# A gated cross-attention block with a butterfly feed-forward: the first stacks by quarters, ScalarE's share of two stagings, and normalisations placed a quarter earlier

## The chip, the cores and the metric

The kernel runs on one NeuronCore of a Trainium2 chip. Its engines are TensorE (PE; its weight loads are shown as PEld), VectorE (DVE), ScalarE (ACT), GpSimd (POOL) and SyncE (SP), which here only issues DMAs. The metric is the device time of one execution in microseconds (us).

## The reference

Four batches, 512 rows of x (width 256) each, 1024 rows of context. Inputs and outputs are float32.

```python
def layernorm(x): return (x - mean(x)) / sqrt(var(x) + 1e-5)      # over the last axis
# x (4,512,256), ctx (4,1024,256)
q = (layernorm(x) @ Wq.T + bq)    # 16 heads of 16
k = ctx @ Wk.T + bk;  v = ctx @ Wv.T + bv
scores = einsum('bhtd,bhsd->bhts', q, k) * 16 ** -0.5
scores = where(s > t, finfo.min, scores)          # causal: only the first 512 rows of ctx can count
scores = where(padding_mask, finfo.min, scores)
x = x + tanh(g_xattn) * (softmax(scores) @ v @ Wo.T + bo)
h = layernorm(x) @ W_exp + b_exp                  # 256 -> 1024
h = butterfly(h, up_weights)                      # 10 stages over 1024, 2x2 mixes of pairs i, i ^ 2**stage
h = gelu(h + up_bias)                             # exact gelu
h = butterfly(h, down_weights)
x = x + tanh(g_ffn) * (h @ W_con + b_con + down_bias)
```

## The kernel before

**Tiling.** Batches are numbered from 0. A batch is worked on in four quarters of four heads; n = 0 to 15 counts the quarters over the four batches. Activations lie as 128-row tiles (four for a batch), their transposes as [128 of the width, 512 rows]. Both butterflies are folded into the feed-forward weights on the chip: the low stages are multiplied as 128x128 matrices on TensorE, the three top stages (which pair whole 128-row blocks) are mixed block by block on VectorE. After this a feed-forward layer is two plain matrix products, with weights `Wu` (up) and `Wd` (down).

**Scores in bfloat16 parts.** Queries and keys are split into three bfloat16 parts each (`qp`, `kp`) and laid on top of each other in a *stack* (`Qs`, `Ks`), six products of parts (`TERMS`) beside each other on the contraction axis. So a score block is one matmul. The stacks are built by DMA from `kp` and `qp`: 12 DMAs of 128 KB for each half of eight heads, issued by SP, and one row of constants. There are two stack buffers in turn (`b % 2`).

**The order.** The function `plan` writes one list of steps (name, batch, number). Every engine walks through this same list and does its own part of each step, so the order within each engine is that of the list and an engine that has to wait holds up all its later steps. `weave` merges lists in proportion to the figures in `COST`. `LAG` and `LEAD` say how many score blocks of the next quarter stand ahead of the `MR` step and how many are made early. The steps that matter here:

- LX, LV, XN, XT: statistics of x (VectorE; bn_stats, bn_aggr), the root of the variance (ScalarE) and its inverse (VectorE), the normalised x in tile `xn` (VectorE), its transposes (TensorE), for the attention. YN, YT: the same ahead of the feed-forward. LV numbers at or above the batch count mean the statistics for it.
- CT transposes the context; KP, QP project keys and queries for half of the heads (ScalarE rounds the first part and adds the bias, VectorE makes the second and third through `rest`); VP makes the values. STK issues the stack DMAs of a half. KA, KB add up keys.
- SM: a score block for the row maxima, which VectorE reduces (L836, the tile `rowmax`). MX, MR: the maxima of a quarter are transposed, split in three parts (`mparts`) and put into the stack by three small DMAs (L460).
- ST: transposed scores, exponential on ScalarE (L679) and the causal cut on GpSimd; PV: product with the values; NM: their division by the sums; OT, OP: transposes and output projection; BASE: bias addition; F1, F2: the feed-forward products.
- SEL, SELB, DTR, UB, DST: the low butterfly stages in matrix form, on TensorE with steps of VectorE and GpSimd; EW, FT: transposes of W_exp. UST (L960 to L964): a pair of the 12 that mix the expanded up weight `upY`, which lies in the memory of x of batches 2 and 3 (named X in the trace); UT transposes it to `Wu`. DSD (L896 to L900): a pair of the four that mix `Wd`; DB: the low stages of the down weight.
- XL: loads x of batches 2 and 3, after UT has freed that memory. ROWS (L752 to L754): additions and scalings of the bias rows. LATE: on SP, loads that aren't needed first.

PSUM: two banks take all the miscellaneous products in turn (`ps_misc`), two hold transposed scores, three hold score blocks for maxima.

UST on VectorE does four operations to a pair:

```python
dve.tensor_scalar(ta, upY[:, a, :], w[:, 0:1], None, ALU.mult)
link(dve.tensor_scalar(tb, upY[:, a, :], w[:, 2:3], None, ALU.mult))
dve.scalar_tensor_tensor(out=upY[:, a, :], in0=upY[:, c, :], scalar=w[:, 1:2], in1=ta, ...)
link(dve.scalar_tensor_tensor(out=upY[:, c, :], in0=upY[:, c, :], scalar=w[:, 3:4], in1=tb, ...))
```

## Time and profile before

| | us |
|---|---|
| median of 3 runs (lowest, highest) | 525.8 (524.45, 527.95) |
| the profiled execution: its time, its span | 525.16, 523.0 |
| TensorE busy, share of the span | 406.4, 78% |
| VectorE busy | 295.6, 57% |
| ScalarE busy | 192.6, 37% |
| GpSimd busy | 164.8, 32% |
| mean granted clock of TensorE | 0.856 |

Busy time is that of instructions with work; matmuls overlap, and a busy TensorE may run at half its clock. The span is from the first to the last record of one execution. In rows, L numbers are lines of the kernel before, "[4.83 <-DVE stack L952]" means that the engine was idle 4.83 us ahead of the row and that a result of VectorE's line L952 ended it. The granted clock is a share of the full 2.4 GHz; its lower level is 1.2 GHz. The trace has two records (x2) for each float32 matmul and transpose of the program.

### The profile page before, as it was taken

The page shows a single profiled execution, that of the slowest core. Times are in us where ns is not written, and L with a number is a line of the kernel's source. Part 1 is how long each engine was busy: PE and PEld are TensorE (multiplying, and loading weights), DVE is VectorE, ACT ScalarE, POOL GpSimd, SP SyncE. Part 2 cuts the span into 40 slices and gives each one's busy share as a digit, 9 for nine tenths or more (in the row PEclk, how much of TensorE's full clock was granted, in tenths as well). Part 3 has the DMA queues.
Part 4 walks back from the last instruction along what each step waited for, and adds up shares of the span by engine and source line. Part 5 has one row for each costly group of instructions (what it writes and reads, how often), then busy time and mean ns, then how long its engine had stood idle before and what let it go on. Part 6 is the DMA issues. An engine that isn't in the chain of part 4 may idle for free. (4 is left out here: it accounts for less than half of the span.)

```text
span 523.0 us, 6475 instructions
## 1 busy us (share of the span) xinstructions
PE 406.4 (78%) x2012; PEld 233.0 (45%) x2012; DVE 295.6 (57%) x1014; ACT 192.6 (37%) x316; POOL 164.8 (32%) x289
## 2 busy tenths in 40 slices
PE   3838679696636495959899859698999799697797
PEld 2435343363213363524356645243576334265356
DVE  4404965758999746965446468754656943204101
ACT  2400142242214263425653333266533566332230
POOL 8418413735754110233312102333211611120200
PEclk9957658599566787989899969899999899899699
DMA  9799905500901200286500004772000000000001
GB/s 251 87 185 251 156 7 75 90 1 3 115 8 42 82 1 0 57 108 82 83 0 22 22 0 60 104 92 33 10 22 13 2 1 2 12 11 20 1 0 40
DMA packets 30109, 28.11 MB, mean 54 GB/s; under 512 B 6386, under 2 KB 29368, under 8 KB 29948
## 3 DMA queue, kind: packets, MB, share of 16 engines
q1 hardware_dynamic: 28892, 26.60, 30.0%
q0 software_dynamic: 640, 0.59, 0.7%
q10 hardware_dynamic: 544, 0.52, 0.4%
q8 instruction: 16, 0.26, 0.2%
q14 instruction: 17, 0.14, 0.1%
HBM read 12.62 MB, written 2.10 MB: 28 GB/s over the span
## 5 line engine op out<-in xcount | busy, mean ns | idle before, releaser
L836 DVE CUSTOM_DVE_ANT_0 ps_sm<-ps_sm,tri 128x384 f32<-128x384 f32 (+3 forms) x256 | 120.4, 515 | 64.1 <-PE ps_sm L1118 62.7
L582 POOL TENSOR_SCALAR_AFFINE_SELECT probs<-probs 128x256 f32<-128x256 f32 (+1 forms) x160 | 63.1, 398 | 280.9 <-ACT probs L679 278.2
L679 ACT ACTIVATE probs<-ps_st 128x512 f32<-128x512 f32 x160 | 90.2, 596 | 103.7 <-PE ps_st L1142 102.6
L1142 PE MATMUL ps_st<-stack 100*128 100x512 bf16 (+3 forms) x256 | 65.7, 337 | 22.3 <-DMA stack<-mparts 14.8
L1118 PE MATMUL ps_sm<-stack 97*128 97x384 bf16 (+3 forms) x256 | 67.4, 330 | 9.1 <-DVE rowmax L836 9.1
L1189 PE MATMUL ps_misc<-xnT,Wu 128*128 128x512 f32 x128 | 60.5, 620 | 3.6 <-ACT hT L696 2.9
L1199 PE MATMUL ps_misc<-Wd,hT 128*128 128x256 f32 x256 | 58.0, 382 | 1.0 <-ACT hT L696 0.8
L1199 PEld LDWEIGHTS ps_misc<-Wd,hT 128*128 128x128 f32 x256 | 48.3, 191 | 9.3 <-ACT hT L696 1.7
L1162 PE MATMUL ps_oacc<-probs,Vs 128*32 128x256 f32 (+3 forms) x512 | 48.6, 477 | 0.2
L919 DVE TENSOR_TENSOR ob<-ps_misc,X 128x256 f32<-128x256 f32 x16 | 6.8, 425 | 70.1 <-PE ps_misc L1199 70.1
L1142 PEld LDWEIGHTS ps_st<-stack 100*128 100x128 bf16 x256 | 25.5, 108 | 46.1 <-DMA stack<-mparts 16.6
L1118 PEld LDWEIGHTS ps_sm<-stack 97*128 97x128 bf16 x256 | 23.0, 103 | 50.0 <-DVE rowmax L836 23.5
L1189 PEld LDWEIGHTS ps_misc<-xnT,Wu 128*128 128x128 f32 x128 | 24.5, 199 | 35.3 <-issue 34.1
L836 DVE DVE_READ_ACCUMULATOR2_ANT rowmax<- 128x1 f32 x256 | 36.1, 141 | 0.0
L987 PE MATMUL ps_misc<-ident,xn 128*128 128x128 f32 x64 | 13.9, 389 | 24.0 <-DVE xn L776 24.0
L696 ACT ACTIVATE hT<-ps_misc,cols 128x512 f32<-128x512 f32 x32 | 21.3, 686 | 22.6 <-PE ps_misc L1189 22.5
L1023 PE MATMUL ps_misc<-WT,ctxT 128*128 128x256 f32 x64 | 17.7, 430 | 9.8 <-DVE stack L937 9.8
L1012 PE MATMUL ps_misc<-xnT,WT 128*128 128x512 f32 x32 | 19.1, 727 | 8.0 <-DVE rest L786 8.0
L987 PEld LDWEIGHTS ps_misc<-ident,xn 128*128 128x128 f32 x64 | 11.3, 202 | 26.4 <-DVE xn L776 26.4
L1162 PEld LDWEIGHTS ps_oacc<-probs,Vs 128*32 128x32 f32 x512 | 12.3, 114 | 22.5 <-issue 19.5
L664 ACT ACTIVATE kp<-ps_misc,cols 128x512 bf16<-128x512 f32 x8 | 5.5, 687 | 44.9 <-PE ps_misc L1012 32.1
L1023 PEld LDWEIGHTS ps_misc<-WT,ctxT 128*128 128x128 f32 x64 | 13.7, 218 | 12.9 <-DVE stack L937 9.9
(143 smaller groups left out, 556.0 us busy)
## 6 DMA issues: line engine op xcount, KB each, us to landing
stack<-kp SPq DMA_DIRECT2D x48, 128.0 KB
stack<-qp SPq DMA_DIRECT2D x48, 128.0 KB
ctxA<-in_ctx_dram SPq DMA_DIRECT2D x8, 512.0 KB, 7.0
X<-in_x_dram SPq DMA_DIRECT2D x4, 512.0 KB, 5.0
out_dram<-ob SPq DMA_DIRECT2D x16, 128.0 KB, 1.7
Wu<-in_L_ffn_W_exp_dram SPq DMA_DIRECT2D x1, 1024.0 KB, 8.8
Wd<-in_L_ffn_W_con_dram SPq DMA_DIRECT2D x1, 1024.0 KB, 10.4
stack<-mparts SPq DMA_DIRECT2D x48, 4.0 KB, 1.7
```

The source lines that it names most:

```text
L582: pool.affine_select(out=v, in_=v, compare_op=ALU.is_ge, fill=0.0, base=0, pattern=[[0, nblk], [1, P]], channel_multiplier=-1).then_inc(ma ...
L679: act.activation(probs[:, T * (n % P_RING):T * (n % P_RING) + T], ST[n % ST_RING][:, :], ACT.Exp, scale=SCALE).then_inc(exp_done, 1)
L696: drain(act.activation(hT[:, i, :], bank("F1", b, i, 0)[:, :], ACT.Gelu, bias=hb[:, i:i + 1]), "F1", b, i, 0)
L836: ins = dve.tensor_tensor_reduce(out=SM[n % SM_RING][:, at:at + w], in0=SM[n % SM_RING][:, at:at + w], in1=tri[:, T - w:T], scale=1.0, sca ...
L987: ins = pe.transpose(dst[:, P * n:P * n + P], src, ident[:, :])
L1012: ins = pe.matmul(dst[:, :], WT[:, w, c, P * i:P * i + P], src[:, c, :], start=(c == 0), stop=(c == KC - 1))
L1023: ins = pe.matmul(dst[:, D * u:D * u + D], ctxT[:, c, P * kt:P * kt + P], WT[:, 2, c, :], start=(c == 0), stop=(c == KC - 1))
L1118: ins = pe.matmul(SM[n % SM_RING][:, at:at + w], Qs[b % 2][0:KROWS + 1, hh, P * qt:P * qt + P], Ks[b % 2][0:KROWS + 1, hh, 0:w], start=Tru ...
L1142: ins = pe.matmul(ST[n % ST_RING][:, at:at + w], Ks[b % 2][0:KROWS + 4, h, P * kt:P * kt + P], Qs[b % 2][0:KROWS + 4, h, P * kt:T], start= ...
L1162: ins = pe.matmul(OACC[32 * j:32 * j + 32, P * kt:T], Vs[b % 2][:, kt, 4 * g + j, :], probs[:, at:at + T - P * kt], start=(kt == 0), stop= ...
L1189: ins = pe.matmul(dst[:, :], Wu[:, c, P * i:P * i + P], xnT[:, c, :], start=(c == 0), stop=(c == KC - 1))
L1199: ins = pe.matmul(dst[:, 0:D], hT[:, n, P * i:P * i + P], Wd[:, n, :], start=(n == 0), stop=(n == NI - 1))
```

## The change

In the list of steps and in what the steps do:

1. **Start.** The first context tile is loaded ahead of x. K's first half is projected before the query's weights are transposed and before XN. For this first half the weights get a copy of their own in a quarter-wise order (`WTfirst`), with four more small bias loads on GpSimd. The first half's stacks are loaded in two quarters of four heads (24 DMAs of 64 KB in place of 12 of 128 KB, with a semaphore for each quarter, so the first score blocks wait for the first 12 and the constants' rows only). ROWS, the second half's projections and its STK go behind MR 0 0; the loads of `stage79` go from LATE to ROWS on SP, and x of batch 1 goes first in LATE.
2. **Roots.** `mv1`, `r1`, `mv2`, `r2` replace `mv` and `rstd`: each batch's statistics keep a place of their own. The roots of batches 2 and 3 are made together.
3. **Scalings on ScalarE.** New steps USA (24 scalings) and DSA (8) make the two scaled tiles of a pair on ScalarE, in a buffer `scaled` of four slots; UST and DSD keep the two updates on VectorE. USA stands one pair ahead of UST. Semaphores in both directions (`up_scaled`, `up_mixed`) hold them together.
4. **Places.** DTR and UB go from the first quarter into the second. DSD goes from the end of the fourth quarter into the fifth, DB into the sixth.
5. **Normalisations ahead.** LX 2, LX 3, LV 2 and XN 2 stand at the end of the fourth quarter, behind XL; XN 3 at the end of the sixth. XT and CT then open a batch's first quarter, and KP, QP and STK stand ahead of the previous batch's OT and OP. So does STK on SP ahead of that quarter's MR.
6. **End.** In the last batch's quarters one F2 of batch 2 stands instead of two; one follows the last PV, and two stand between YN and YT.
7. `LAG` 2 to 3, `LEAD` 5 to 6, `COST` of UST 4 to 2.

```diff
-LAG = 2
+LAG = 3
...
-LEAD = 5
+LEAD = 6
...
-    order = [("LX", 0, 0), ("LV", 0, 0), ("WT", 0, 1), ("PADB", 0, 0), ("CT", 0, 0), ("WT", 0, 0),
-             ("XN", 0, 0), ("XT", 0, 0), ("KP", 0, 0), ("QP", 0, 0), ("STK", 0, 0), ("KA", 0, 0),
-             ("PAD", 0, 0), ("GATE", 0, 0)]
-    order += steps("EW", 0, 4) + [("FT", 0, 0), ("WT", 0, 2), ("WT", 0, 3), ("ROWS", 0, 0),
-                                  ("LATE", 0, 0)]
-    order += sel[:2] + [("KB", 0, 0)] + steps("VP", 0, 2)
-    order += weave(scores_for_max(0), [("KP", 0, 1), ("QP", 0, 1), ("STK", 0, 1)] + sel[2:4] +
-                   dst[:6])
+    order = [("WT", 0, 1), ("CT", 0, 0), ("PADB", 0, 0), ("LX", 0, 0), ("LV", 0, 0), ("KP", 0, 0),
+             ("WT", 0, 0), ("XN", 0, 0), ("XT", 0, 0), ("QP", 0, 0), ("STK", 0, 0), ("KA", 0, 0),
+             ("PAD", 0, 0), ("GATE", 0, 0), ("LATE", 0, 0), ("WT", 0, 2)]
+    order += steps("EW", 0, 4) + [("FT", 0, 0), ("WT", 0, 3)] + steps("VP", 0, 2) + sel[:1]
+    order += weave(scores_for_max(0), sel[1:3])
     ahead = scores_for_max(1)
-    order += [("MX", 0, 0)] + ahead[:LAG] + [("MR", 0, 0), ("LX", 1, 0), ("LV", 1, 0)]
-    order += ahead[LAG:LEAD] + sel[4:5] + [("XN", 1, 0)]
+    order += [("MX", 0, 0)] + ahead[:LAG] + [("MR", 0, 0), ("KP", 0, 1), ("QP", 0, 1), ("KB", 0, 0),
+                                             ("STK", 0, 1), ("ROWS", 0, 0), ("LX", 1, 0), ("LV", 1, 0)]
+    order += weave(ahead[LAG:LEAD], sel[3:5] + [("XN", 1, 0)])
 
...
+    n_up = 3 * NI // 2
+    ust = [s for i in range(n_up + 1) for s in ([("USA", 0, i)] if i < n_up else []) +
+           ([("UST", 0, i - 1)] if i else [])]
+    dsd = [s for i in range(NI // 2 + 1) for s in ([("DSA", 0, i)] if i < NI // 2 else []) +
+           ([("DSD", 0, i - 1)] if i else [])]
     ub = steps("UB", 0, NI)
     fill[0] = ([("XT", 1, 0), ("CT", 1, 0), ("KP", 1, 0), ("QP", 1, 0), ("STK", 1, 0)] + sel[5:] +
+               [("KA", 1, 0), ("CM", 0, 0), ("SELB", LOW - 1, 0), ("SELB", LOW - 1, 1)])
+    fill[1] = (weave(steps("DTR", 0, 2) + ub, [("VM", 0, 0), ("C1", 0, 0)] + steps("VP", 1, 2)) +
+               [("KP", 1, 1), ("QP", 1, 1)] + [("MP", 0, 0)] + ust[:6])
+    fill[2] = [("STK", 1, 1)] + ust[6:] + [("KB", 1, 0)] + steps("BASE", 0, NT)
+    fill[3] = (steps("UT", 0, 4) + [("XL", 2, 0), ("XL", 3, 0), ("CM", 1, 0), ("VM", 1, 0)] +
+               [("LX", 2, 0), ("LX", 3, 0), ("LV", 2, 0), ("XN", 2, 0)])
+    fill[0] = weave(fill[0], dst[:6])
+    fill[1] = weave(fill[1], dst[6:11])
+    fill[2] = weave(fill[2], dst[11:])
...
-        first[n] = f2
-        fill[n] = [("OT", p, 0)] + steps("OP", p, NT)
+        out = [("OT", p, 0)] + steps("OP", p, NT)
         if more:
-            fill[n] += [("LX", x, 0), ("LV", x, 0), ("MP", b, 0), ("XN", x, 0), ("XT", x, 0),
-                        ("CT", x, 0), ("YN", p, 0), ("KP", x, 0), ("QP", x, 0), ("STK", x, 0)]
-            fill[n + 1] = ([("KA", x, 0)] + steps("VP", x, 2) + steps("BASE", b, NT) +
-                           [("KP", x, 1), ("QP", x, 1), ("YT", p, 0)])
+            first[n] = [("XT", x, 0), ("CT", x, 0)] + f2
+            fill[n] = ([("KP", x, 0), ("QP", x, 0), ("STK", x, 0)] + out +
+                       [("LV", p + 3, 0), ("YN", p, 0), ("MP", b, 0), ("KA", x, 0)] +
+                       (dsd if b == 1 else []))
+            fill[n + 1] = (steps("VP", x, 2) + steps("BASE", b, NT) +
+                           (steps("DB", 0, 4) if b == 1 else []) +
+                           [("KP", x, 1), ("QP", x, 1), ("YT", p, 0), ("XN", x + 1, 0)][:3 + (x + 1 < NB)])
...
-            fill[n] += [("LV", x, 0), ("MP", b, 0), ("YN", p, 0)] + steps("BASE", b, NT)
+            first[n] = f2
+            fill[n] = out + [("LV", p + 3, 0), ("MP", b, 0), ("YN", p, 0)] + steps("BASE", b, NT)
             fill[n + 1] = [("YT", p, 0), f1[:NI // 2], f1[NI // 2:]]
-            fill[n + 2] = steps("F2", p, NT)[:1]
-            fill[n + 3] = steps("F2", p, NT)[1:2]
+            fill[n + 3] = steps("F2", p, NT)[:1]
...
-    f2 = steps("F2", p - 1, NT)[NT // 2:]
-    order += [("PV", p, 3 * HG - 1), f2[0], ("NM", p, HG - 1), f2[1], ("OT", p, 0)]
-    order += steps("OP", p, NT) + [("LV", p + 2, 0), ("YN", p, 0), ("YT", p, 0)]
+    f2 = steps("F2", p - 1, NT)[1:]
+    order += [("PV", p, 3 * HG - 1), f2[0], ("NM", p, HG - 1), ("OT", p, 0)]
+    order += steps("OP", p, NT) + [("LV", p + 3, 0), ("YN", p, 0)] + f2[1:] + [("YT", p, 0)]
...
+        def wait_stack(eng, b, q):
+
+
+            if b == 0 and q < 2:
+                eng.wait_ge(stack_loaded[b][q], 16 * (2 * len(TERMS) + 3 * (q == 0)))
+            else:
+                eng.wait_ge(stack_loaded[b][2 * (q // 2)],
+                            16 * (2 * len(TERMS) + 1 + (2 if b < 2 else 0)))
...
+            load_ctx(0, 0, ctx_loaded[0])
             load_x(0)
-            load_ctx(0, 0, ctx_loaded[0])
...
                 elif name == "LATE":
+                    load_x(1)
                     load("wcon", Wd[:, :, :], W_con.rearrange("(t p) d -> p t d", p=P))
-                    load_x(1)
+                elif name == "ROWS":
                     load_wtop(0)
...
+
+                    sides = ((Ks[b % 2], kp, k_split, 1), (Qs[b % 2], qp, q_split, 0))
+                    for q in range(2 if b == 0 and i == 0 else 1):
+                        for dst, parts, split, side in sides:
+                            sp.wait_ge(split, 2 * b + i + 1)
+                            for r, t in enumerate(TERMS):
+                                if b == 0 and i == 0:
+                                    sp.dma_start(dst[HD * r:HD * (r + 1), 4 * q:4 * q + 4, :],
+                                                 parts[64 * q:64 * q + 64, t[side], :]).then_inc(
+                                                     stack_loaded[0][q], 16)
+                                else:
+                                    sp.dma_start(dst[HD * r:HD * (r + 1), heads, :],
+                                                 parts[:, t[side], :]).then_inc(done, 16)
...
+                elif name == "USA":
+
+                    if i == 0:
+                        act.wait_ge(loaded["stage79"], 16 * 2 * (STAGES - LOW))
+                        act.wait_ge(chain_ready, 2)
+                        wait_drained(act, "UB", 0, NI - 1, 0)
+                    a, c, w = up_pair(i)
+                    if i >= PAIRS:
+                        act.wait_ge(up_mixed, max(mixed_before(i), i - 3))
+                    for u in range(2):
+                        ins = act.activation(scaled[:, i % 4, u, :], upY[:, a, :], ACT.Copy,
+                                             scale=w[:, 2 * u:2 * u + 1])
+                    ins.then_inc(up_scaled, 1)
...
+                    a, c, w = up_pair(i)
+                    dve.wait_ge(up_scaled, i + 1)
+                    dve.scalar_tensor_tensor(out=upY[:, a, :], in0=upY[:, c, :], scalar=w[:, 1:2],
+                                             in1=scaled[:, i % 4, 0, :], op0=ALU.mult, op1=ALU.add)
+                    dve.scalar_tensor_tensor(out=upY[:, c, :], in0=upY[:, c, :], scalar=w[:, 3:4],
+                                             in1=scaled[:, i % 4, 1, :], op0=ALU.mult,
+                                             op1=ALU.add).then_inc(up_mixed, 1)
+                    dve.wait_ge(up_mixed, i + 1)
...
                     w, src, key = (0, xnT, "XT") if name == "QP" else (1, ctxT, "CT")
-                    if b == 0:
+                    n = 2 * b + i
+                    if n == 0:
+                        pe.wait_ge(first_ready, 2 - w)
+                    elif b == 0:
                         wait_drained(pe, "WT", 0, w, 0)
                     wait_drained(pe, key, b, 0, KC - 1)
                     dst = take(name, b, i, 0)
                     for c in range(KC):
-                        ins = pe.matmul(dst[:, :], WT[:, w, c, P * i:P * i + P], src[:, c, :],
+                        weights = WT[:, w, c, P * i:P * i + P] if n else WTfirst[:, w, c, :]
+                        ins = pe.matmul(dst[:, :], weights, src[:, c, :],
```

What the change moves on three engines follows as rows of their programs, in program order, a row being a line number (each kernel's own), the operation, and the tiles written and read.

VectorE at the first maxima, before. `WT<-ps_misc,tg` is the scaled output weight, `rows` and `ob` are bias rows, `stack<-ps_misc` is the multipliers' copy of the weight path (L937), `Vs` are values, `ps_sm,rowmax` a score block's maximum.

```order
L746 TENSOR_SCALAR WT<-ps_misc,tg 128x512
L752 TENSOR_TENSOR rows<-rows,ob 128x256
L753 TENSOR_SCALAR rows<-rows,tg 128x256
L754 TENSOR_SCALAR rows<-rows,tg 128x256
L937 COPY stack<-ps_misc 128x16 x2
L941 TENSOR_TENSOR stack<-ps_misc,stack 128x32 x2
L805 TENSOR_TENSOR Vs<-ps_misc,rows 128x16x16 x4
L836 ISA ps_sm,rowmax<-ps_sm,tri 128x512
```

VectorE at the same place, after.

```order
L891 COPY cols<-ps_misc 128x16
L826 TENSOR_SCALAR WT<-ps_misc,tg 128x512
L885 TENSOR_TENSOR Vs<-ps_misc,rows 128x16x16 x4
L1014 COPY stack<-ps_misc 128x16 x2
L916 ISA ps_sm,rowmax<-ps_sm,tri 128x512
L916 ISA rowmax 128x1
```

The three steps on `rows` are gone from here (they follow the first MR), and the value tiles' step L885 now stands ahead of the copies L1014.

VectorE from the last row maxima of the fourth quarter, before: `small<-ps_misc` are CM and VM, `Wd<-Wd,stage` is the first of the down staging's four pairs.

```order
L836 ISA ps_sm,rowmax<-ps_sm,tri 128x384
L836 ISA rowmax 128x1
L816 COPY small<-ps_misc 128x2
L820 TENSOR_TENSOR small<-ps_misc,cols 128x2
L896 TENSOR_SCALAR up_tmp<-Wd,stage 128x256
L897 TENSOR_SCALAR up_tmp<-Wd,stage 128x256
L898 SCALAR_TENSOR_TENSOR Wd<-Wd,stage,up_tmp 128x256
L900 SCALAR_TENSOR_TENSOR Wd<-Wd,stage,up_tmp 128x256
```

VectorE there, after: `lnst` and `mv` are the statistics of x, `r` the inverse roots.

```order
L896 COPY small<-ps_misc 128x2
L900 TENSOR_TENSOR small<-ps_misc,cols 128x2
L801 BN_STATS lnst<-X 128x6 x4
L804 BN_AGGR mv<-lnst 128x2 x4
L801 BN_STATS lnst<-X 128x6 x4
L804 BN_AGGR mv<-lnst 128x2 x4
L916 ISA ps_sm,rowmax<-ps_sm,tri 128x512
L916 ISA rowmax 128x1
L817 TENSOR_SCALAR r<-mv 128x8
L791 RECIPROCAL r<-r 128x8
L792 TENSOR_TENSOR r<-r 128x8
L793 TENSOR_TENSOR r<-r 128x8
```

The four pairs of the down staging are gone, and the statistics of batches 2 and 3 and the roots of both stand in their place, with one score block between.

SP from the third quarter's last maxima row into the fifth quarter, before: `X` are x of batches 2 and 3, `kp` and `qp` the stack DMAs of batch 2's first half, `mparts` a maxima row.

```order
L460 DMA stack<-mparts 1x16x128 x3
L374 DMA X<-in_x_dram 128x4x256 x2
L460 DMA stack<-mparts 1x16x128 x3
L444 DMA stack<-rowsrc 1x8x512
L450 DMA stack<-kp 16x8x512 x6
L454 DMA stack<-qp 16x8x512 x6
L378 DMA ctxA<-in_ctx_dram 128x4x256
L460 DMA stack<-mparts 1x16x128 x3
```

SP there, after.

```order
L506 DMA stack<-mparts 1x16x128 x3
L414 DMA X<-in_x_dram 128x4x256 x2
L485 DMA stack<-rowsrc 1x8x512
L500 DMA stack<-kp 16x8x512 x6
L500 DMA stack<-qp 16x8x512 x6
L506 DMA stack<-mparts 1x16x128 x3
L418 DMA ctxA<-in_ctx_dram 128x4x256
L506 DMA stack<-mparts 1x16x128 x3
```

A maxima row (`mparts x3`) that stood ahead of the 13 stack DMAs now stands behind them.

TensorE from the last PV on, before: `Wd,hT` is F2 (8 matmuls each), `ident` a transpose, `WT,On` OP, `xnT,Wu` F1.

```order
L1162 MATMUL ps_oacc<-probs,Vs 32x256 x4
L1199 MATMUL ps_misc<-Wd,hT 128x256 x8
L987 MATMUL ps_misc<-ident,oT 128x128 x4
L1199 MATMUL ps_misc<-Wd,hT 128x256 x8
L987 MATMUL ps_misc<-ident,On 128x128 x8
L1179 MATMUL ps_misc<-WT,On 128x256 x8
L987 MATMUL ps_misc<-ident,xn 128x128 x8
L1189 MATMUL ps_misc<-xnT,Wu 128x512 x16
L1199 MATMUL ps_misc<-Wd,hT 128x256 x32
```

TensorE there, after.

```order
L1239 MATMUL ps_oacc<-probs,Vs 32x256 x4
L1276 MATMUL ps_misc<-Wd,hT 128x256 x8
L1060 MATMUL ps_misc<-ident,oT 128x128 x4
L1060 MATMUL ps_misc<-ident,On 128x128 x8
L1256 MATMUL ps_misc<-WT,On 128x256 x8
L1276 MATMUL ps_misc<-Wd,hT 128x256 x16
L1060 MATMUL ps_misc<-ident,xn 128x128 x8
L1266 MATMUL ps_misc<-xnT,Wu 128x512 x16
L1276 MATMUL ps_misc<-Wd,hT 128x256 x32
```

One F2 is left between the last PV and the transposes of `On`, and two stand between OP and the transposes of `xn`.

## Rows read from the trace of the kernel before

**Rows 1.** The page, part 1: busy us, share of the span, instructions

```profile
PE 406.4 (78%) x2012; PEld 233.0 (45%) x2012; DVE 295.6 (57%) x1014; ACT 192.6 (37%) x316; POOL 164.8 (32%) x289
```

**Rows 2.** Stretches: length, busy PE PEld DVE ACT POOL, PEclk, DMA share, GB/s

```profile
127.00:162.30 35.30, 15.89 (x74) 5.30 (x72) 34.26 (x99) 7.33 (x13) 21.56 (x33) 0.61 0.43 62
228.00:230.00 2.00, 0.28 (x1) 0.09 (x1) 0.41 (x4) 0.00 (x0) 0.00 (x0) 1.00 1.15 129
230.00:232.00 2.00, 0.00 (x0) 0.00 (x0) 0.00 (x0) 0.41 (x1) 0.00 (x0) 0.66 0.89 223
240.00:300.00 60.00, 55.86 (x316) 32.86 (x310) 29.45 (x124) 29.45 (x46) 14.64 (x34) 0.97 0.28 45
```

**Rows 3.** Timeline of the start: start us, us, instruction, [idle before <-releaser]

```profile
18.69 0.69 ACT L664 ACTIVATE kp<-ps_misc,cols 128x512 bf16<-128x512 f32 x1 [3.15 <-PE ps_misc L1012]
...
38.80 0.53 DVE L752 TENSOR_TENSOR rows<-rows,ob 128x256 f32<-128x256 f32 x1 [10.36 <-DMA ob<-in_L_ffn_down_bias_dram]
...
41.08 6.29 PE L1023 MATMUL ps_misc<-WT,ctxT 128*128 128x256 f32 x16 [9.77 <-DVE stack L937]
...
47.20 0.38 PE L1118 MATMUL ps_sm<-stack 97*128 97x512 bf16 x1
```

**Rows 4.** Timeline of TensorE at DTR's transposes

```profile
100.51 1.12 PE L987 MATMUL ps_misc<-ident,stack 128*128 128x128 f32 x4 [4.83 <-DVE stack L952]
```

**Rows 5.** Timeline at the fourth and fifth quarters

```profile
174.03 1.13 SPq L374 DMA_DIRECT2D X<-in_x_dram  x2
...
181.91 2.08 PE L1097 MATMUL ps_misc<-Wd,hT 128*128 128x256 f32 x4 [5.48 <-DVE Wd L900]
...
199.13 1.40 DVE L723 BATCH_NORM_STATS2 lnst<-X 128x6 f32<-128x256 f32 x4
...
205.76 1.97 PE L987 MATMUL ps_misc<-ident,xn 128*128 128x128 f32 x8 [6.09 <-DVE xn L776]
```

**Rows 6.** Timeline at the second projections of batches 2 and 3

```profile
216.10 1.26 SPq L450 DMA_DIRECT2D stack<-kp  x2
...
231.59 0.69 ACT L664 ACTIVATE kp<-ps_misc,cols 128x512 bf16<-128x512 f32 x1 [6.80 <-DMA stack<-qp]
...
233.21 3.75 PE L1012 MATMUL ps_misc<-xnT,WT 128*128 128x512 f32 x4 [4.42 <-DVE rest L786]
...
336.80 3.47 PE L1012 MATMUL ps_misc<-xnT,WT 128*128 128x512 f32 x4 [3.57 <-DVE rest L786]
```

**Rows 7.** Timeline of TensorE behind the last PV

```profile
467.59 3.72 PE L1199 MATMUL ps_misc<-Wd,hT 128*128 128x256 f32 x16
...
477.46 3.72 PE L1179 MATMUL ps_misc<-WT,On 128*128 128x256 f32 x16 [0.68 <-ACT On L653]
...
486.29 1.97 PE L987 MATMUL ps_misc<-ident,xn 128*128 128x128 f32 x8 [5.10 <-DVE xn L776]
...
488.93 16.52 PE L1189 MATMUL ps_misc<-xnT,Wu 128*128 128x512 f32 x32 [0.68 <-ACT xnT L653]
```

**Rows 8.** Lines of VectorE, 127 to 162.3 us: count | busy us, mean ns | idle

```profile
L962 DVE SCALAR_TENSOR_TENSOR X<-X,stage,up_tmp 128x257 f32<-128x257 f32 x12 | 6.7, 558 | 0.4
L961 DVE TENSOR_SCALAR up_tmp<-X,stage 128x257 f32<-128x257 f32 x12 | 5.8, 483 | 0.0
L960 DVE TENSOR_SCALAR up_tmp<-X,stage 128x257 f32<-128x257 f32 x12 | 4.4, 370 | 0.0
```

**Rows 9.** Lines of ScalarE over the span, shapes kept apart

```profile
L629 ACT COPY X<-ps_misc 128x257 f32<-128x257 f32 x8 | 3.0, 374 | 2.4 <-PE ps_misc L1090 2.2
...
L638 ACT ACTIVATE Wd<-ps_misc,tg 128x512 f32<-128x512 f32 x4 | 2.8, 690 | 8.4 <-PE ps_misc L1097 8.4
```

**Rows 10.** Tile X, 170 to 200 us: the DMAs of L374

```profile
DMA to landing us min/median/max: 3.8/4.2/4.6
```

**Rows 11.** The page, part 5: count | busy us, mean ns | idle, releaser

```profile
L836 DVE CUSTOM_DVE_ANT_0 ps_sm<-ps_sm,tri 128x384 f32<-128x384 f32 (+3 forms) x256 | 120.4, 515 | 64.1 <-PE ps_sm L1118 62.7
...
L1189 PE MATMUL ps_misc<-xnT,Wu 128*128 128x512 f32 x128 | 60.5, 620 | 3.6 <-ACT hT L696 2.9
```

168 lines of the change are left out of this document (89 added, 79 removed).

## The prediction

> **What bounds the kernel now.** I read the page's shares first: TensorE is busy 406.4 of 523.0 us [rows 1], so its idle time and its slow clock have to be explained, and 117 us are the most there is to win. Next I cut the span into stretches [rows 2]. From 240 to 300 TensorE is busy 55.9 of 60 us at a granted clock of 0.97: there it is the bound, and work taken off other engines brings nothing. From 127 to 162.3 it is the other way round: VectorE is busy 34.3 of 35.3 us, TensorE 15.9, at a clock of 0.61. Elsewhere there are single stalls, which the timeline of TensorE names. 9.8 us at 41.1, because the multipliers' copy L937 stands behind the row additions L752, which wait 10.4 us for a bias row [rows 3]. 4.8 us at 100.5 for L952 [rows 4]. 5.5 us at 181.9 for the down staging on VectorE and 6.1 us at 205.8 for batch 2's normalised tile [rows 5]; batch 3 has the same 6.1 us again. 4.4 and 3.6 us where the second projection of batches 2 and 3 waits through VectorE and ScalarE for the first half's stack DMAs [rows 6]. At the end 5.1 us ahead of the last batch's transposes [rows 7]. An idle time is paid again in clock: the projection at 233.2 takes 3.75 us and that at 336.8 3.47, where 4 such matmuls at the higher level take about 1.9 (half of it).
>
> **The sum** is made against the profiled execution, 525.2 us (span 523.0 and 2.2 around it), 0.6 under the median of 525.8.
>
> *Start.* The wait for the bias row leaves TensorE's way: ROWS is behind the first maxima. But queries come later. K's bias now needs the last of eight small loads of GpSimd instead of four, and on VectorE K's three splitting steps stand ahead of XN. K's rounding, now at 18.7 [rows 3], goes to about 15.6, XN to 18 and the end of the query split to 28.5, 5 us later than now. What TensorE does after that (weight transposes, values, one selection product) brings the first score block to about 40, not 47.2: 7 us. After it VectorE counts, up to batch 1's transposes; it gets the 2.0 us of ROWS, one more score block (about 1 us) and a round trip for the second projection (1.5 us). 3 us are left. Bounds: 7 if that work finds gaps, -2 if the biases land late. SP issues 24 half-size DMAs instead of 12, 7 us more at 0.6 each (two of them take 1.13 [rows 5]); what stands behind them (rows, W_con, batch 1's x) is needed only after 50. With the queue full stack bytes flow at 129 GB/s [rows 2], so the first quarter's 0.77 MB takes 6 us and is in by 34: hidden. If it were not, it costs at most the 6.
>
> *DTR.* Its two transposes stand behind one more PV, a score block and ST: 2 of the 4.8 us [rows 4], bounds 0 and 4.8.
>
> *Up staging.* VectorE loses L960 and L961, 4.4 + 5.8 = 10.2 us where it is the bound [rows 8]. ScalarE gets 24 scalings. No row shows one from on-chip memory with a column as scale: a copy of this shape out of PSUM is 0.374 us, one with such a scale at twice the columns 0.690 [rows 9]. I take 0.48, nearer the first since its columns are these: 11.5 us on an engine busy 7.3 of the 35.3 [rows 2]. A pair is then 0.96 us for ScalarE and 1.1 for VectorE (L962, 0.558, twice [rows 8]); ScalarE keeps ahead, up to three pairs. At 0.69 a pair is 1.4 and ScalarE leads: 3.5 us less. Its exponentials wait behind scalings up to 1 us. I take 8 us, bounds 4 and 10.
> No trace of before has this operation. The Trainium skill (ScalarE: Activation LUTs, What ACT_TABLE_LOAD costs) has 186 ns and 0.833 ns an element with 93 ns more for a column operand, 93 ns of it overlapped back to back. That gives an estimate of 0.40 to 0.49 us a scaling; by it the sum would be the same.
>
> *Fourth to fifth quarter, batch 2.* The down staging leaves this place, 5.5; XN 2 is ahead of the fifth quarter, 6.1 [rows 5]; KP 2 0 and its DMAs come some 10 us earlier, so the second projection no longer waits, 4.4 [rows 6], with 1.2 for a row maximum beside it; and 3.8 of slow clock at projection and DB. Together 21. Two new waits come in.
> First, LX 2 needs x, whose DMA can't start before the last UT. Today it is issued at 174.0 and the second piece lands at most 4.6 us after its issue, about 179.3 [rows 5, 10]. VectorE needs 6.6 us from the first statistics (199.1) to TensorE's first transpose (205.8) [rows 5], and a score block lies between: 177.9 + 6.6 + 0.9 = 185.4. TensorE ran dry at 176.4 (181.9 less 5.5), has only a score block and an ST more, and idles 8 us. ScalarE's exponentials queue behind this square root too, VectorE's maxima behind LX 2.
> Second, SP issues the 13 DMAs of STK ahead of MR 1 1. From the first issue (216.1) to ScalarE's release (231.6) they take 15.5 us [rows 6], bytes-bound. The first issue comes 5 us after KP 2 0 starts, so the maxima row lands 21 us after it, while TensorE's work up to the ST that needs it is about 16 us (two projections 4, OP 3.7 [rows 7], transposes, PV and score blocks 8). 5 to 6 us, and 2 of slow clock after the two. That rests on the row waiting for the bytes ahead: the context load, issued right behind the stack DMAs, raised the rate from 129 to 223 GB/s only at 230 [rows 2]. The Trainium skill (DMA: Bandwidth & Descriptors, Queues, rings and completion order) says that each DMA engine consumes descriptors in ring order, while a later one may finish before an earlier one. By its first half the wait stands; by its second the row would pass, and the gain of batch 2 would be 10.
> 21 - 8 - 6 - 2 = 5. Bounds 0 (waits of 10 and 8) and 12.
>
> *Batch 3.* XN 3 needs no load and lies a quarter ahead: 6.1, 3.6 [rows 6], 1.2, and 3.5 of slow clock: 14.4. The second wait costs 3.5 here (two F2, 7 us, stand ahead of KP 3 0, and LV and YN slow what follows) and 1.5 of clock. Gain 9, bounds 5 and 14.
>
> *End.* One F2 (3.72 [rows 7]) less ahead of the last PV: 3 us, the rest being under waits for ScalarE. From the last PV to F1, now 21.3 us (467.6 to 488.9) [rows 7]: one F2 goes, 3.7; the transposes of On then wait 1.2 for NM; OP is followed by two F2, 7.4, in place of the 5.1 idle; transposes at full clock save 0.9. Net 1.1. F1's 32 matmuls take 16.52 [rows 7], against 15.1 as the mean over the kernel (60.5 / 4 [rows 11]), itself with slow starts: 2.4 back. Together 6.5, rounded to 7, bounds 4 and 9.
>
> Sum: 3 + 2 + 8 + 5 + 9 + 7 = 34. 525.2 - 34 = **491**. LAG and LEAD shift row maxima by a block: nothing, since the maxima row still waits for the same DMA.
>
> **The rivals.**
> *The stalls are paid, the savings only in part* (chance 0.25). Up staging gives 4, start and DTR 0; the new waits are 10 and 7 us, so batch 2 gives 21 - 10 - 7 - 2 = 2; batch 3 gives 6, the end 5: 17, about 508. For it: from 127 to 162.3 GpSimd, busy 21.6 us [rows 2], shares the time with VectorE, and the change packs more into the first three quarters. Against: TensorE has 19 us of slack there.
> *Maxima rows pass the stack bytes* (0.15). The second wait shrinks to SP's issue time; batch 2 gives 6 more, batch 3 3.5, the clock 2: about 480. Against it stands the rate that rose only at 230.
> *ScalarE and VectorE go in lock-step* (0.04), the one that ends slower. If VectorE waits for each scaling and ScalarE for each update, a pair costs 0.96 + 1.1, two hand-overs of up to 0.68 (what TensorE waits for a copy of ScalarE [rows 7]), a row maximum (0.52 [rows 11]) and two exponentials (0.69 each, as the other 512-column activation [rows 9]): 5.3 us, against 2.0 today (0.37 + 0.48 + 1.1). Everything else gives 26, so it is slower from 26/12 = 2.2 us more a pair; at 3.3 more it is 40 - 26 = 14: about 539. Against: four slots, and few updates need a scaling less than two behind.
> *Nothing measurable* (0.05): waits as in the first rival, and the up staging bound by ScalarE at 1.4 us a pair with VectorE's maxima behind it: 520 to 530.
>
> **Numbers.** Forecast 0.51, its own range 484 to 500. A measurement of this kernel can tell about 1% from no change. Faster by over 1% (under 520.5) 0.92, within 0.05, slower 0.03 (the lock-step where it is complete). Range: from just under the second rival, 479, to just over the first, 509.
>
> **What would show it.** First score block near 40. From first to last pair of the up staging about 25 us, with TensorE's clock over 0.61. A TensorE wait of about 8 us at the end of the fourth quarter, for the square roots of statistics that wait for x: the surest new row. A wait for the maxima DMA at the fifth quarter's first ST, 3 to 6 us, and again in batch 3; none of projections for stack DMAs. At the end no idle before the transposes of YT. I am wrong if the x wait is absent, if scalings take over 0.7 us, if VectorE waits for ScalarE over 0.5 us a pair, or if the first score block stays near 47.

## The result and the profile after

The changed kernel takes 496.8 us (median of 4 runs, 494.15 to 498.35) against 526.2 of the kernel before (4 runs): ratio 0.943, 95% interval 0.939 to 0.947. In a later series on one chip it took 496.7 (6 runs) against 527.2. Forecast were 491 us and a range of 479 to 509. The profiled execution of the changed kernel took 498.35 us (span 496.6). Every number is of executions in the fast state; one slow execution (495.9 us, of the kernel with XN ahead of K) is left out.

The page after, parts 1 and 5; the columns are those of [rows 1, 11]:

```profile
PE 408.9 (82%) x2012; PEld 229.1 (46%) x2012; DVE 286.3 (58%) x988; ACT 209.8 (42%) x354; POOL 167.3 (34%) x293
...
L1219 PE MATMUL ps_st<-stack 100*128 100x512 bf16 (+3 forms) x256 | 66.4, 335 | 26.8 <-DMA stack<-mparts 19.1
```

TensorE's busy time is 2.5 us longer than before, so what was won is idle time. TensorE waits 19.1 us in all for the DMAs of maxima rows (`mparts`), 14.8 before.

There are 16 transposed-score matmuls to a quarter, so their counts over time give the start of each quarter in each kernel, to 0.25 us. They are numbered from 0 here, so quarter 3 is the fourth. Cut at four of these starts, the spans compare like this:

| from | before | after | won | forecast |
|---|---|---|---|---|
| start to quarter 0 | 69.0 | 61.75 | 7.25 | 3 (start) |
| quarter 0 to 3 | 90.25 | 80.5 | 9.75 | 10 (DTR, up staging) |
| quarter 3 to 7 | 109.0 | 110.0 | -1.0 | 5 (batch 2) |
| quarter 7 to 11 | 101.5 | 98.25 | 3.25 | 9 (batch 3) |
| quarter 11 to the end | 153.25 | 146.1 | 7.15 | 7 (end) |
| sum | 523.0 | 496.6 | 26.4 | 34 |

The same stretches as rows, with the columns of [rows 2]. The two of batches 2 and 3 of the kernel before:

```profile
159.25:268.25 109.00, 84.08 (x440) 45.94 (x441) 71.71 (x257) 49.10 (x80) 26.00 (x54) 0.84 0.32 54
268.25:369.75 101.50, 85.69 (x468) 50.44 (x468) 62.32 (x229) 44.73 (x73) 25.42 (x53) 0.93 0.31 43
```

And after, from quarter 0 on:

```profile
61.75:142.25 80.50, 64.11 (x292) 30.32 (x290) 60.37 (x184) 37.23 (x76) 62.26 (x83) 0.73 0.63 88
142.25:252.25 110.00, 86.73 (x440) 46.18 (x440) 75.56 (x263) 55.24 (x91) 30.61 (x58) 0.83 0.31 54
252.25:350.50 98.25, 86.97 (x468) 49.86 (x469) 58.66 (x217) 44.74 (x73) 25.16 (x54) 0.93 0.31 44
350.50:496.60 146.10, 127.41 (x663) 77.27 (x663) 57.30 (x220) 57.31 (x92) 27.82 (x64) 0.96 0.04 12
```

For batch 2 the idle time of TensorE (length less busy) went from 24.9 to 23.3 us, and its busy time, for the same 440 matmuls, from 84.1 to 86.7. Executions differ here: the second profile of the changed kernel has 26.1 us idle and 85.0 busy. The timeline of TensorE shows the new waits there:

```profile
170.07 1.97 PE L1060 MATMUL ps_misc<-ident,xn 128*128 128x128 f32 x8 [6.15 <-DVE xn L856]
...
195.34 0.61 PE L1219 MATMUL ps_st<-stack 100*128 100x512 bf16 x1 [3.96 <-DMA stack<-mparts]
...
210.08 1.53 PE L1174 MATMUL ps_misc<-Wd,hT 128*128 128x256 f32 x4 [2.87 <-DVE On L957]
...
300.25 0.61 PE L1219 MATMUL ps_st<-stack 100*128 100x512 bf16 x1 [4.86 <-DMA stack<-mparts]
...
315.92 3.26 PE L1089 MATMUL ps_misc<-xnT,WT 128*128 128x512 f32 x4 [2.03 <-DVE rest L865]
```

The waits of [rows 5] at 181.9 and 205.8 and those of [rows 6] for stack bytes are gone, and the two forecast ones are there: for x (6.15) and for the maxima row behind the stack DMAs (3.96 in batch 2, 4.86 in batch 3). Two more are for VectorE and were not forecast: 2.87 at 210.08 and 2.03 at 315.92. In VectorE's order BASE's four additions (L968) stand ahead of the first, and ahead of `rest` in the second too. VectorE's timeline at the first:

```profile
205.36 3.02 DVE L968 SCALAR_TENSOR_TENSOR X<-mp,cols,X 128x256 f32<-128x256 f32 x4 [0.66 <-POOL X L615]
```

The timeline of SP, and below it of VectorE where it waits for x:

```profile
159.06 1.13 SPq L414 DMA_DIRECT2D X<-in_x_dram  x2
...
180.52 4.19 SPq L500 DMA_DIRECT2D stack<-kp  x6
184.76 3.85 SPq L500 DMA_DIRECT2D stack<-qp  x6
188.65 1.88 SPq L506 DMA_DIRECT2D stack<-mparts  x3
```

```profile
162.82 1.41 DVE L801 BATCH_NORM_STATS2 lnst<-X 128x6 f32<-128x256 f32 x4 [2.39 <-DMA X<-in_x_dram]
```

The first piece of x lands 3.8 us after its issue, and the statistics of batches 2 and 3, the roots and XN follow: that is the 6.15. The maxima row's parts were ready on VectorE at 186.6; SP came to it at 188.65. From issue to landing its three DMAs then took, by the view of the tile `mparts` in this place:

```profile
DMA to landing us min/median/max: 5.4/5.4/5.9
```

A quarter earlier, at 157.3, with no stack DMA in front, the same view has 1.7 us. Behind the stack DMAs of batch 3, at 293.0, it has 6.0.

The end of the timeline of TensorE, which answers to [rows 7]:

```profile
451.88 3.72 PE L1256 MATMUL ps_misc<-WT,On 128*128 128x256 f32 x16 [0.78 <-ACT On L731]
455.43 7.07 PE L1276 MATMUL ps_misc<-Wd,hT 128*128 128x256 f32 x32
462.34 1.34 PE L1060 MATMUL ps_misc<-ident,xn 128*128 128x128 f32 x8
464.35 3.70 PE L1266 MATMUL ps_misc<-xnT,Wu 128*128 128x512 f32 x8 [0.68 <-ACT xnT L731]
468.53 10.54 PE L1266 MATMUL ps_misc<-xnT,Wu 128*128 128x512 f32 x24 [0.48 <-ACT hT L775]
```

No idle time is left ahead of the transposes, and they and F1 run at the higher clock: 1.34 us instead of 1.97, 14.2 instead of 16.5.

### The profile page after: what moved, and what is told of

It reads as the page before. It is cut to its first block, busy times and chain, and to the rows that moved or that the text cites. A ratio compares the mean times of both kernels' runs of the same rounds, so it can differ in the third digit from the quotient of the medians.

```text
span 496.6 us, 6519 instructions
## 1 busy us (share of the span) xinstructions
PE 408.9 (82%) x2012; PEld 229.1 (46%) x2012; DVE 286.3 (58%) x988; ACT 209.8 (42%) x354; POOL 167.3 (34%) x293
## 4 chain that ended last, share of the span: by engine, by line
PE 57%; DVE 18%; ACT 6%; DMA 6%; SPq 6%; issue 4%; POOL 2%; ACTq 0%; DVEq 0%; POOLq 0%
PE ps_misc L1266 12%; PE ps_misc L1276 11%; PE ps_oacc L1239 6%; PE ps_st L1219 6%; PE ps_misc L1060 5%; PE ps_sm L1195 5%; SPq L500 5%; DMA stack<-mparts 4%; PE ps_misc L1089 4%; PE ps_misc L1100 4%; DVE ps_sm L916 3%; ACT probs L758 2%; DVE rest L865 2%; DMA cols<-in_L_xattn_bq_dram 1%; ACT L758 1%
## 5 line engine op out<-in xcount | busy, mean ns | idle before, releaser
L632 POOL TENSOR_SCALAR_AFFINE_SELECT probs<-probs 128x256 f32<-128x256 f32 (+1 forms) x160 | 59.7, 378 | 248.3 <-ACT probs L758 245.0
L1219 PE MATMUL ps_st<-stack 100*128 100x512 bf16 (+3 forms) x256 | 66.4, 335 | 26.8 <-DMA stack<-mparts 19.1
L1195 PE MATMUL ps_sm<-stack 97*128 97x384 bf16 (+3 forms) x256 | 69.4, 338 | 8.2 <-DVE rowmax L916 8.1
L1266 PE MATMUL ps_misc<-xnT,Wu 128*128 128x512 f32 x128 | 58.8, 604 | 4.0 <-ACT hT L775 3.4
L1239 PE MATMUL ps_oacc<-probs,Vs 128*32 128x256 f32 (+3 forms) x512 | 51.3, 501 | 1.8 <-POOL probs L632 1.6
L1219 PEld LDWEIGHTS ps_st<-stack 100*128 100x128 bf16 x256 | 24.2, 105 | 52.0 <-DMA stack<-mparts 20.8
L1266 PEld LDWEIGHTS ps_misc<-xnT,Wu 128*128 128x128 f32 x128 | 23.8, 194 | 34.6 <-issue 33.5
L916 DVE DVE_READ_ACCUMULATOR2_ANT rowmax<- 128x1 f32 x256 | 35.5, 139 | 0.0
L1060 PE MATMUL ps_misc<-ident,xn 128*128 128x128 f32 x64 | 12.5, 352 | 20.8 <-DVE xn L856 19.8
L1239 PEld LDWEIGHTS ps_oacc<-probs,Vs 128*32 128x32 f32 x512 | 12.6, 116 | 26.4 <-issue 22.2
L1060 PEld LDWEIGHTS ps_misc<-ident,xn 128*128 128x128 f32 x64 | 9.9, 182 | 23.3 <-DVE xn L856 21.6
L1100 PE MATMUL ps_misc<-WT,ctxT 128*128 128x256 f32 x64 | 19.9, 469 | 0.1
L640 POOL TENSOR_TENSOR X<-X,rows 128x256 f32<-128x256 f32 x16 | 12.3, 800 | 17.1 <-DVE xn L856 17.1
L1256 PE MATMUL ps_misc<-WT,On 128*128 128x256 f32 x64 | 16.6, 390 | 1.7 <-ACT On L731 1.0
## 6 DMA issues: line engine op xcount, KB each, us to landing
Wd<-in_L_ffn_W_con_dram SPq DMA_DIRECT2D x1, 1024.0 KB, 10.1
```

The costliest lines, as they stand in the source:

```text
L632: pool.affine_select(out=v, in_=v, compare_op=ALU.is_ge, fill=0.0, base=0, pattern=[[0, nblk], [1, P]], channel_multiplier=-1).then_inc(ma ...
L916: ins = dve.tensor_tensor_reduce(out=SM[n % SM_RING][:, at:at + w], in0=SM[n % SM_RING][:, at:at + w], in1=tri[:, T - w:T], scale=1.0, sca ...
L1060: ins = pe.transpose(dst[:, P * n:P * n + P], src, ident[:, :])
L1100: ins = pe.matmul(dst[:, D * u:D * u + D], ctxT[:, c, P * kt:P * kt + P], WT[:, 2, c, :], start=(c == 0), stop=(c == KC - 1))
L1195: ins = pe.matmul(SM[n % SM_RING][:, at:at + w], Qs[b % 2][0:KROWS + 1, hh, P * qt:P * qt + P], Ks[b % 2][0:KROWS + 1, hh, 0:w], start=Tru ...
L1219: ins = pe.matmul(ST[n % ST_RING][:, at:at + w], Ks[b % 2][0:KROWS + 4, h, P * kt:P * kt + P], Qs[b % 2][0:KROWS + 4, h, P * kt:T], start= ...
```

## The experiments

Twelve kernels ran, in three series on one chip each, with the kernel before beside them (527.2, 526.0 and 526.5 us). Each number is a median of 5 to 10 runs. The three medians of the kernel before differ by 1.2 us, so a difference of that size between kernels of two series says nothing. The first series had the changed kernel in it again.

> The changed kernel itself, so that the other runs of this series have it beside them on the same chip. Every theory: 496 to 498 us, with the waits of 6.2 us for the normalised tile of batch 2 and of 4.0 and 4.9 us for the maxima rows in the trace.

Measured: 496.7 us (493.6 to 498.8); the waits were 7.65 for xn and 4.73 for the maxima row of batch 2.

**Scalings back on VectorE.**

```diff
 UST (its two waits ahead of the first pair are left out here):
-dve.wait_ge(up_scaled, i + 1)
+dve.tensor_scalar(scaled[:, i % 4, 0, :], upY[:, a, :], w[:, 0:1], None, ALU.mult)
+link(dve.tensor_scalar(scaled[:, i % 4, 1, :], upY[:, a, :], w[:, 2:3], None, ALU.mult))
 (DSD likewise; USA and DSA do nothing on ScalarE)
```

> The changed kernel with the 24 and 8 scalings back on VectorE, all else as changed. Theory (VectorE is the bound in the up staging, 10.2 us of work leave it): the stretch from the third to the fourth quarter's first transposed score, 23.0 us in the changed kernel, grows by 7 to 9 us, the four pairs of the down staging add 1 to 3, together 505 to 508 us. Rival (the gain there comes from the new places of the steps, and ScalarE's part only moves work about): 496 to 499 us. Second rival (ScalarE and VectorE hold each other up over the semaphores): faster than the changed kernel, 490 to 495 us.

Measured: 506.6 us (502.8 to 509.4), 9.9 more than changed. The stretch from the third to the fourth quarter, changed and with the scalings on VectorE:

```profile
119.25:142.25 23.00, 14.32 (x70) 3.86 (x68) 22.38 (x66) 14.77 (x34) 22.08 (x29) 0.63 0.58 69
```

```profile
119.75:150.50 30.75, 14.37 (x70) 4.75 (x68) 29.78 (x83) 6.23 (x11) 24.18 (x33) 0.60 0.43 52
```

The matmuls are the same 70 and VectorE fills the stretch in both; it is 7.75 us longer with 7.4 us more of VectorE work. Ahead of quarter 5 the difference has grown to 10.25, with the down staging. Both rivals fall. The scalings on ScalarE, and the second update on VectorE, in the changed kernel:

```profile
L663 ACT ACTIVATE hT<-X,stage 128x257 f32<-128x257 f32 x24 | 10.6, 501 | 3.6 <-DVE X L1036 3.6
...
L1036 DVE SCALAR_TENSOR_TENSOR X<-X,stage,hT 128x257 f32<-128x257 f32 x12 | 9.1, 756 | 0.0
```

ScalarE waited 3.6 us in all for VectorE. VectorE never stood idle for ScalarE ahead of either update.

**The maxima row ahead of the stack DMAs**, on SP alone:

```diff
+for x in range(2, NB):
+    order.remove(("STK", x, 0))
+    order.insert(order.index(("MR", x - 1, 1)) + 1, ("STK", x, 0))
```

> The changed kernel with the stack DMAs of the first halves of batches 2 and 3 behind the maxima row on SP, not ahead of it; nothing moves on another engine. Theory (the maxima row waits 8.1 us for SP to issue the stack DMAs and then lands in 5.4 us instead of 1.7 among their bytes): TensorE's waits of 4.0 us at 195.3 and 4.9 us at 300.2 go, the row lands 1.7 us after its issue, and since the second projections come some 25 us later the stacks are still in time: 487 to 491 us. Rival (the wait only moves, since the stack DMAs start 8 us later, at 188 instead of 180.5, and the second projection or the next score blocks wait for them): 495 to 498 us.

Measured: 486.5 us (485.5 to 488.9), ratio to before 0.923 (0.919 to 0.926); 10.2 less than changed. SP's queue, and the row's landing:

```profile
185.19 1.77 SPq L509 DMA_DIRECT2D stack<-mparts  x3
187.07 0.69 SPq L488 DMA_DIRECT2D stack<-rowsrc  x1
187.80 3.84 SPq L503 DMA_DIRECT2D stack<-kp  x6
```

```profile
DMA to landing us min/median/max: 1.7/1.7/1.7
```

Both waits for the row are gone. By the time, the rival falls. Its mechanism is there in batch 3, though: batch 2's second projection doesn't wait for stack bytes, whose DMAs start 7 us later, but batch 3's does, through ScalarE and VectorE, as in [rows 6] (timelines of ScalarE and TensorE):

```profile
300.86 0.69 ACT L746 ACTIVATE kp<-ps_misc,cols 128x512 bf16<-128x512 f32 x1 [4.71 <-DMA stack<-qp]
...
302.48 3.56 PE L1092 MATMUL ps_misc<-xnT,WT 128*128 128x512 f32 x4 [3.43 <-DVE rest L868]
```

It was 3.57 us before the change and 2.03, for VectorE, in the changed kernel. The other four kernels with this order have it as well, at 3.3 to 4.5 us. The gain is still more than the 8.8 us of the two waits; batch 2's busy time fell from 86.7 to 83.0 us as well, at a clock of 0.88 instead of 0.83, and that of batch 3 from 87.0 to 84.0, at 0.96 instead of 0.93.

**Normalisation ahead of K's splitting.**

```diff
-order = [..., ("LV", 0, 0), ("KP", 0, 0), ("WT", 0, 0), ("XN", 0, 0), ("XT", 0, 0), ...
+order = [..., ("LV", 0, 0), ("XN", 0, 0), ("KP", 0, 0), ("WT", 0, 0), ("XT", 0, 0), ...
```

> The changed kernel with one step moved at the start: batch 0's normalisation on VectorE ahead of the splitting of K, where VectorE is idle for 3.2 us waiting for K's bias. Theory (the query's chain sets the first score block, and K's splitting ahead of XN is what made it late: 5.85 us of XN's delay): the transposes of xn start at about 15.6 instead of 21.0, the first score block at about 34 instead of 39, and 4 to 5 us arrive at the end: 492 us. Rival (behind the first score VectorE or the weight path, not the query, sets the time of batch 1's transposes): the first score comes early and the end is the same within 1 us, 496 us.

Measured: 491.8 us (488.3 to 494.0), ratio 0.932 (0.927 to 0.936), 4.9 less; first score block at 35.5 instead of 39.0, first transposed score 58.25 instead of 62.0. The query's chain did set the first score block. What held XN back was K's splitting, which waits for K's bias, as the changed kernel's start shows (ScalarE, VectorE, TensorE):

```profile
14.89 0.69 ACT L743 ACTIVATE kp<-ps_misc,cols 128x512 bf16<-128x512 f32 x1 [3.51 <-DMA cols<-in_L_xattn_bq_dram]
...
18.21 2.75 DVE L856 TENSOR_SCALAR xn<-X,mv,r 128x256 f32<-128x256 f32 x4
...
21.02 1.97 PE L1060 MATMUL ps_misc<-ident,xn 128*128 128x128 f32 x8 [7.74 <-DVE xn L856]
```

**Both moves.**

> The changed kernel with both moves of the first series: the maxima row ahead of the stack DMAs on SP, and batch 0's normalisation ahead of K's splitting on VectorE. They lie in different stretches, so by every theory the gains (10.2 and 4.6 us) add up: 481 to 484 us. If they don't, the early start is waited away at the third or fourth quarter (UT's wait for VectorE, the x that is waited for): 485 to 486 us.

Measured: 481.9 us (478.9 to 483.3), ratio 0.915 (0.911 to 0.918): 44 us faster than the kernel before, 3% faster than the changed one. They add up: 14.8 us less, where the two alone gave 10.2 and 4.9.

**Batch 2's normalisation elsewhere.** Two kernels on top of the two moves. The first:

```diff
 fill[3]: -[("LX", 2, 0), ("LX", 3, 0), ("LV", 2, 0), ("XN", 2, 0)]
 first[4]: -[("XT", 2, 0), ("CT", 2, 0)]
 fill[4]: +[LX 2, LX 3, LV 2, XN 2, XT 2, CT 2] ahead of KP 2 0
```

> As b_two_moves, and batch 2's statistics, roots, normalisation and transposes inside the fifth quarter instead of at the end of the fourth and the start of the fifth. Theory (TensorE idles 6 to 8 us because ScalarE's square root, and behind it the exponentials, and VectorE's maxima wait for x, which can't be loaded earlier): that idle time goes and 4 to 7 us are won, 476 to 479 us. Rival (placed later, the first projection of batch 2 and its 12 stack DMAs are late, and the second projection waits for them as in the kernel before, or TensorE has no work to put in there): within 1 us of b_two_moves, or slower.

Measured: 481.8 us, the same. TensorE's wait was still 8.22 us (5.93 with both moves alone), since the steps had moved by only a few places:

```profile
163.60 1.97 PE L1064 MATMUL ps_misc<-ident,xn 128*128 128x128 f32 x8 [8.22 <-DVE xn L860]
```

So this edit did not test the place. The second put them behind OT and OP:

> As b_two_moves, but statistics, roots, normalisation, transposes and projections of batch 2 stand behind OT and OP of batch 0 in the fifth quarter, as in the kernel before; the down staging and DB stay where the change put them, and the maxima row stays ahead of the stack DMAs. b_xn2_inside had moved them by a few steps only and kept the wait (8.2 us). Theory (the change's place for batch 2 costs the wait for x, some 6 to 8 us, and saves the idle 6 us for xn and the second projection's wait for the stack DMAs of some 4 us): within 4 us of b_two_moves, more likely slower, 482 to 486 us, with no idle time at the start of the fifth quarter, about 6 us ahead of xn's transposes and up to 4 us at the second projection. Rival (with x already in memory the steps hide behind the projections): faster, 474 to 478 us.

Measured: 483.1 us (482.8 to 484.0), ratio 0.918 (0.915 to 0.921), so 1.2 us or nothing more than with both moves, which ran on another chip. The wait for x is gone and one for xn of 7.5 us is back at its old place; batch 2's stack bytes keep nobody waiting (those of batch 3 do, 3.47 us at TensorE):

```profile
174.65 1.97 PE L1066 MATMUL ps_misc<-ident,xn 128*128 128x128 f32 x8 [7.51 <-DVE xn L862]
```

**No quartering**, on the changed kernel and on the two moves: 12 stack DMAs, four bias loads, no `WTfirst`.

```diff
-for q in range(2 if b == 0 and i == 0 else 1):
+for q in range(1):
...
-weights = WT[:, w, c, P * i:P * i + P] if n else WTfirst[:, w, c, :]
+weights = WT[:, w, c, P * i:P * i + P]
 (and the waits, the biases and the copies that go with them)
```

> The changed kernel without the quartering of the first stacks: K's and Q's first half from the common weights, four bias loads on GpSimd instead of eight, 12 stack DMAs of 128 KB, one wait for all of them. Theory of the prediction (quartering is hidden; the new place of ROWS is what brings the first score block ahead, and the four more bias loads cost 1.5 us): the first score block at 37.5 to 40, 495 to 498 us. Rival (the first score block is early only because it waits for a quarter's bytes): it comes at 42 to 44, and the end 3 to 5 us later, 500 us.

> As b_two_moves, without the quartering (as in e5_no_quarters). There quartering changed nothing, since TensorE came to the first score block later than the bytes. Here the first score block comes 5 us earlier, at 34. Theory (the cover of values and selection products still lasts longer than the bytes, since XN, the query's split and all that follows move together): 480 to 483 us, the first score block at 33.5 to 34.5. Rival (the half stack's DMAs, 12 of 128 KB, are now what ends last): first score block at 37 or later, 484 to 486 us.

Measured: 496.9 us (494.2 to 498.1) and 482.0 (480.3 to 483.0), both the same as with quartering. The first score block came at 38.5 and 34.5, against 39.0 and 34.1 with it. The edit also takes four bias loads away, and K's rounding starts 1.5 us earlier for it (13.4 instead of 14.9), so what quartering alone is worth isn't separated from what its loads cost. Only in the second kernel does TensorE wait for the bytes at all:

```profile
34.48 0.82 PE L1178 MATMUL ps_sm<-stack 97*128 97x512 bf16 x4 [1.45 <-DMA stack<-qp]
```

**The old end.**

```diff
-    fill[n + 3] = steps("F2", p, NT)[:1]
+    fill[n + 2] = steps("F2", p, NT)[:1]
+    fill[n + 3] = steps("F2", p, NT)[1:2]
 (and behind the last PV: F2, NM, F2, OT, OP, LV, YN, YT)
```

> The changed kernel with F2 of batch 2 placed as before: two ahead of the last PV, two behind it, none between YN and YT. Theory (the two F2 fill the 5 us in which TensorE waited for the last normalisation, and keep its clock up for F1): 6 to 7 us slower than changed, 503 us, with an idle time of 5 us ahead of the last transposes and F1's 32 matmuls at 16.5 us instead of about 14. Rival (the F2 are the same work elsewhere and the exponentials set the last quarters): 498 to 500 us.

Measured: 503.6 us (500.6 to 506.4), 6.9 more. The idle time and F1's slow start are back:

```profile
466.66 1.97 PE L1061 MATMUL ps_misc<-ident,xn 128*128 128x128 f32 x8 [5.11 <-DVE xn L857]
469.31 5.57 PE L1267 MATMUL ps_misc<-xnT,Wu 128*128 128x512 f32 x8 [0.68 <-ACT xnT L732]
```

**DTR back in the first quarter.**

```diff
 fill[0]: +steps("DTR", 0, 2) + ub[:2]
 fill[1]: -weave(steps("DTR", 0, 2) + ub, [...  +weave(ub[2:], [...
```

> The changed kernel with DTR and the first two UB back at the end of the first quarter. Theory (the 4.8 us wait for L952 comes back in whole or in part): the first quarter, from its first transposed score to that of the second, 33.5 us in the changed kernel, grows by 2 to 4 us; the end comes 1 to 3 us later, 497.5 to 499.5 us. Rival (the wait was gone for another reason, such as the earlier wtop loads' place, or the second quarter gets shorter by as much): 495.5 to 497.5 us.

Measured: 497.6 us (497.3 to 504.3), 0.9 more, which the measurement can't tell from nothing. The wait is back at 5.56 us, and the first quarter is 7.0 us longer (40.5 instead of 33.5), but the stretch to quarter 3 is only 3.0 longer and the rest gives that back too:

```profile
95.69 1.11 PE L1061 MATMUL ps_misc<-ident,stack 128*128 128x128 f32 x4 [5.56 <-DVE stack L1030]
```

**ROWS alone**, on the kernel before:

```diff
-("WT", 0, 3), ("ROWS", 0, 0),
+("WT", 0, 3),
-[("MR", 0, 0), ("LX", 1, 0), ...
+[("MR", 0, 0), ("ROWS", 0, 0), ("LX", 1, 0), ...
```

> The kernel before with one step moved: ROWS on VectorE from ahead of the copies of the weight path to behind the first MR. Theory (ROWS is what costs 9.8 us of idle TensorE at 41, and VectorE is the bound from there on, so that only part arrives): the first score block at 37 to 39 instead of 47.2, the first transposed score 3 to 6 us earlier than 69.0, and the end at 519 to 523 us. Rival (the bias rows' loads or the stack DMAs of the first half stand just behind and end the wait at the same time): the first score block at 43 or later, 525 to 527 us.

Measured: 523.1 us (521.0 to 524.4), ratio 0.993 (0.991 to 0.996), 3.4 less than before. The first score block comes at 36.1 instead of 47.2, 11 us earlier, but the first transposed score only 1.2 us earlier; another 3 us come in the stretch from there to quarter 3, 87.2 instead of 90.2. TensorE has a new wait, and SP shows why:

```profile
49.90 5.86 SPq L454 DMA_DIRECT2D stack<-qp  x6
55.80 2.13 SPq L460 DMA_DIRECT2D stack<-mparts  x3
...
67.84 0.61 PE L1142 MATMUL ps_st<-stack 100*128 100x512 bf16 x1 [9.76 <-DMA stack<-mparts]
```

```profile
DMA to landing us min/median/max: 9.1/9.4/10.5
```

The maxima row of quarter 0 is behind the second half's stack DMAs, lands 9.4 us after its issue and gives back most of what was won. In the kernel before it stands behind them too, but is issued 5 us after the last of them and lands in 1.8 us.

## Why the prediction was right, and where it was off

The direction, the range and the likeliest case held; the gain was 29.4 us by the medians and 26.4 in the profiled spans, where the sum had 34. That it came so near is in part luck. Batches 2 and 3 gave 2.25 us where the sum had 14 and its first rival, the stalls paid and the savings only in part, still had 8; the start gave 4.25 more than forecast. By its steps:

- **Start, 3 forecast, 7.25 measured.** The first score block came at 38.98, forecast 40. K's rounding (15.6 forecast, 14.9 measured) and XN (18, 18.2) were right, the query's split ended at 30.2, forecast 28.5. Too low was what follows: 4.5 us were taken off for ROWS, a score block and the second projection's round trip, because "after it VectorE counts". From the first score block to the first transposed score it took 23.0 us, against 21.8 before: 1.2 more. The step that failed is that VectorE sets the pace there. TensorE's timeline has no wait after 49.66:

```profile
49.66 0.38 PE L1202 MATMUL ps_misc<-ident,small 128*16 128x128 f32 x1 [0.58 <-DVE small L929]
49.83 3.68 PE L1089 MATMUL ps_misc<-ctxT,WT 128*128 128x512 f32 x4
...
57.79 3.86 PE L1153 MATMUL ps_misc<-hT,Vs 4*128 4x256 f32 x8
...
61.98 0.63 PE L1219 MATMUL ps_st<-stack 100*128 100x512 bf16 x1
```

  VectorE does ROWS meanwhile, from 58.3 to 59.5. The sum didn't ask where the maxima row of quarter 0 stands on SP either. ROWS moved alone brings 1.2 us at the first transposed score, because the row then queues behind the stack DMAs; the change had put KP, QP and STK of the second half behind MR 0 0 as well, and there the row lands in 2.0 us.
- **Quartering, forecast hidden.** Right by two runs, as far as their edit tells it apart from the four bias loads.
- **DTR, 2 forecast:** 0.9 measured, not distinguishable from 0, though 7.0 us in its own quarter. It is given back in the stretches behind; VectorE fills 22.4 us of the 23.0 of the third quarter, which is the likely reason.
- **Up staging, 8 forecast:** 7.75 us in its stretch. The scaling was taken at 0.48 and is 0.50. Two in a row take 0.91 us and eight in a row 3.31, 0.41 each:

```profile
118.48 3.31 ACT L663 ACTIVATE hT<-X,stage 128x257 f32<-128x257 f32 x8
...
131.35 0.91 ACT L663 ACTIVATE hT<-X,stage 128x257 f32<-128x257 f32 x2 [0.48 <-DVE X L1036]
```

  The estimate from the Trainium skill (ScalarE: Activation LUTs, What ACT_TABLE_LOAD costs), 0.49 us alone and 0.40 each back to back, agrees with these rows within 0.02. With the four pairs of the down staging it is 9.9 over the whole kernel, a term that the sum had not got: it counted the move of the down staging (5.5) only.
- **Batch 2, 5 forecast, -1 measured.** The waits that were forecast came: x at 8 (6.15 in one trace, 7.65 and 8.13 in others), the maxima row at 5 to 6 (3.96 and 4.73). The prediction took 16 us of idle time off and put 14 on. The 16 are gone and 10.1 came in their place, so the idle time should have fallen by 5.9 us; it fell by 1.6. The first step that failed is the list of waits: BASE's additions on VectorE, at nothing in the sum, now cost TensorE 2.87 us at 210.08, and the wait for VectorE ahead of UT's first transposes, at 146.3, is 2.50 us long, 1.58 before. The second is the clock, 3.8 us back less 2 us for the new waits, and the 1.2 beside it: the clock stayed as it was, 0.84 and 0.83, and busy time rose by 2.6 us (0.9 in the second profile).
- **The place of XN 2.** The sum had 6.1 us for xn, 4.4 for the stack bytes and 1.2 from it, against the 8 for x: 3.7 net, without the clock. Put back on top of the two moves it costs 1.2 us or nothing. One reason is in the rows: the 4.4 us wait for stack bytes doesn't come back with it. The second projection now has the DB work ahead of it, and in batch 2 even a stack load 7 us later makes nobody wait. No run moved DB alone.
- **Batch 3, 9 forecast, 3.25 measured.** Idle time fell from 15.8 to 11.3 us, where the sum took 10.9 off and put 3.5 on. The row's wait was taken at 3.5 and is 4.86. The second projection waits 2.03 us, now for VectorE, which has BASE's additions ahead of `rest`. And the clock, 2 us net in the sum, gave nothing: 0.93 both times. That is not settled, though: in the four kernels with XN ahead of K, without quartering, with the old end and with DTR early, whose edits leave this stretch alone, it takes 95.1 to 95.8 us with the same two waits (4.6 to 5.0, 2.0) at a clock of 0.96 to 0.98; in both profiles of the changed kernel and with the scalings on VectorE, 98.1 to 98.4 at 0.93.
- **End, 7 forecast:** 7.15 in the stretch, 6.9 by undoing it alone. Its parts, forecast 3, 1.1 and 2.4, are 3.3 up to the last PV, 1.8 from there to F1 and 1.8 in F1.
- **The rivals.** The first rival came nearer for batches 2 and 3 (8 us, 2.25 measured), though not by its longer waits, and was wrong about the start and the up staging. Lock-step did not happen; VectorE never waited for a scaling. "Maxima rows pass the stack bytes" fell: they land in 5.4 to 6.4 us behind them and 1.7 without. By the Trainium skill (DMA: Bandwidth & Descriptors, Queues, rings and completion order) the first half, descriptors in ring order, is what the traces agree with here.

The second wait was priced at 11.5 us over both batches (6, 3.5 and 2 of clock); taking it away brought 10.2, with the wait for stack bytes that came back in batch 3 already off. Its cause, SP's order, was visible in the rows of the order that stand ahead of the prediction, and needed one swap.

What stays open: why the clock fell behind the wait at 315.92 in the changed kernel and not in others with the same wait. Whether batch 3's stack DMAs can come early enough with the maxima row first was not tried. Of the place of XN 3 no run was made, and the shares of `LAG`, `LEAD` and `COST` weren't tried apart.

## What to carry to other kernels

Where a small transfer gates the next stage and large ones share its queue, put the small one first and read its landing time at every such place: behind 12 large ones a maxima row made TensorE wait 9.8 us at the start (ROWS moved alone), 4.0 and 4.9 us later, and each time another order of the issues took it away. Then look at who needs the large ones: moved back 7 us, they cost batch 2 nothing and batch 3 a wait of 3.4 us. Don't count on clock gains stall by stall. Batch 2's stretch had 0.88 when the maxima row's wait went, but 0.84 in another kernel with the same order (both moves, no quartering) and 0.87 in one that still had the wait (DTR early). And an early gain counts only up to the next gate: 11 us at the first score block were 1.2 at the first transposed score, and 7 us in the first quarter were 0.9 at the end.

## What was not expected of the hardware

The same wait can end at either clock. In the changed kernel the four matmuls behind the 2.03 us wait took 3.26 us. In the kernel with XN ahead of K, behind 2.04 us:

```profile
313.06 1.96 PE L1089 MATMUL ps_misc<-xnT,WT 128*128 128x512 f32 x4 [2.04 <-DVE rest L865]
```

In both profiles of the changed kernel the granted clock was 0.50 over most of these matmuls (317 to 319.5 us), in the other kernel 1.00.

VectorE's operations were longer where GpSimd worked beside it. Of XN's four steps at 18.2 us, two overlap GpSimd's sums of keys and the last two don't:

```profile
17.95 1.42 POOL L567 TENSOR_TENSOR pool_tmp<-ctxA 128x512 f32<-128x512 f32 x1
19.45 0.71 POOL L570 TENSOR_TENSOR keys_sum<-pool_tmp 128x256 f32<-128x256 f32 x1
```

```profile
18.21 1.31 DVE L856 TENSOR_SCALAR xn<-X,mv,r 128x256 f32<-128x256 f32 x1
...
20.56 0.40 DVE L856 TENSOR_SCALAR xn<-X,mv,r 128x256 f32<-128x256 f32 x1
```

ScalarE did nothing from 16.3 to 22.2 us. At 168.6 the four steps took 1.38 us in all, with ScalarE busy 1.31 of them and GpSimd 0.32. So it is GpSimd's work and not ScalarE's that goes with the longer steps of this operation. The second update of a pair took 0.62 us on average with the scalings on VectorE in the kernel before and 0.76 in the changed one, with GpSimd busy 22.1 of 23.0 us and ScalarE 14.8 there. Twelve pairs times 0.14 are 1.7 us of what the staging could have won. Which engine does it to the updates was not separated.
